# Mask added in VectorE's maxima pass, and a scatter and a gather of the experts moved four blocks later

**Profiler page.** The page is one execution under the profiler, slowest core; times in us unless marked ns, Lnnn a source line. Parts: engine busy times, 40 slices in busy tenths (PEclk is TensorE's granted clock), DMA queues, the critical chain, the costliest instruction groups (busy, mean ns, idle before and its releaser), DMA issues.

```text
span 1076.2 us, 20493 instructions
## 1 busy us (share of the span) xinstructions
PE 856.6 (80%) x7211; PEld 434.5 (40%) x7237; DVE 627.0 (58%) x1616; ACT 515.8 (48%) x867; POOL 182.7 (17%) x313
## 2 busy tenths in 40 slices
PE   2887898889995649758489996599999945999960
PEld 1232333334443424334323344123333424999960
DVE  1587887666656624254289964365666453555567
ACT  1157786546563303217148775135555523666630
POOL 2231211101100210004012100300000017204114
PEclk8589999989997655577569997579999985999985
DMA  5465542222110130003412200511110051212212
GB/s 126 105 192 168 148 121 69 90 61 62 32 75 1 59 87 21 1 1 100 121 48 74 60 3 1 145 50 39 39 46 2 2 242 61 65 47 75 59 40 71
DMA packets 76072, 75.56 MB, mean 70 GB/s; under 512 B 21376, under 2 KB 65152, under 8 KB 75216
## 3 DMA queue, kind: packets, MB, share of 16 engines
q1 hardware_dynamic: 73504, 67.18, 22.1%
q0 software_dynamic: 2480, 7.21, 2.0%
HBM read 50.66 MB, written 23.13 MB: 69 GB/s over the span
## 4 chain that ended last, share of the span: by engine, by line
PE 67%; DVE 13%; issue 5%; ACT 4%; DMA 4%; POOL 3%; SPq 3%; POOLq 0%; DVEq 0%; ACTq 0%
PE PS L578 14%; PE PS L595 12%; PE PS L638 12%; PE PS L1780 8%; DVE MS L730 4%; PE PS L1790 4%; PE PS L652 3%; PE PS L585 3%; PE PS L326 2%; SPq L825 2%; POOL experts_x L1691 1%; PE PS L173 1%; PE PS L989 1%; PE PS L621 1%; DMA BIG<-MT 1%
## 5 line engine op out<-in xcount | busy, mean ns | idle before, releaser
L730 DVE TENSOR_REDUCE MS<-PS 128x2 f32<-128x512 f32 (+2 forms) x576 | 346.6, 615 | 199.9 <-PE PS L595 134.0
L696 ACT ACTIVATE BIG<-PS 128x1024 f32<-128x1024 f32 (+2 forms) x288 | 260.9, 906 | 191.6 <-PE PS L595 142.3
L578 PE MATMUL PS<-BIG 62*128 62x256 bf16 (+1 forms) x1088 | 225.6, 288 | 83.5 <-DVE MS L730 25.0
L585 PE MATMUL PS<-BIG 64*128 64x256 bf16 (+1 forms) x1088 | 214.3, 275 | 0.0
L638 PE MATMUL PS<-BIG,VA 128*32 128x256 f32 (+1 forms) x2176 | 171.2, 388 | 3.0 <-ACT OT L689 2.2
L578 PEld LDWEIGHTS PS<-BIG 62*128 62x128 bf16 x1088 | 65.6, 96 | 261.9 <-issue 151.1
L1780 PE MATMUL PS<-OT,VA 128*128 128x128 f32 x736 | 97.5, 280 | 0.4 <-ACT OT L1837 0.4
L1780 PEld LDWEIGHTS PS<-OT,VA 128*128 128x128 f32 x736 | 92.2, 197 | 0.6 <-ACT OT L1837 0.6
L794 POOL CAST MB<-MS 128x16 bf16<-128x16 f32 (+1 forms) x72 | 16.0, 222 | 442.2 <-DVE MS L730 335.9
L689 ACT COPY OT<-PS 128x256 f32<-128x256 f32 (+1 forms) x144 | 51.7, 359 | 46.8 <-PE PS L638 46.2
L638 PEld LDWEIGHTS PS<-BIG,VA 128*32 128x32 f32 x2176 | 44.1, 111 | 70.3 <-issue 60.8
(11 more groups left out here) (222 smaller groups left out, 1087.1 us busy)
## 6 DMA issues: line engine op xcount, KB each, us to landing
rows_q<-parts SPq DMA_DIRECT2D x32, 192.0 KB, 2.1
rows_k<-parts SPq DMA_DIRECT2D x32, 192.0 KB, 2.1
BIG<-rows_q SPq DMA_DIRECT2D x64, 96.0 KB
BIG<-rows_k SPq DMA_DIRECT2D x64, 96.0 KB
BIG<-in_ex_w SPq DMA_DIRECT2D x3, 2048.0 KB, 12.0
BIG<-rows_q SPq DMA_DIRECT2D x64, 64.0 KB
BIG<-rows_k SPq DMA_DIRECT2D x64, 64.0 KB
OT<-experts_x SPq DMA_DIRECT2D x46, 64.0 KB
```

The lines of the kernel that those rows point to most:

```text
L578: return nc.tensor.matmul(bank[:, first:first + kw], g.Q6[b.buf][rows, u, qt * P:(qt + 1) * P], g.K6[b.buf][rows, u, 0:kw], start=start, s ...
L585: return nc.tensor.matmul(g.bank[2 * (v % 2) + a][:, core.offset[kt]:core.offset[kt] + n], g.K6[b.buf][rows, v, kt * P:(kt + 1) * P], g.Q6 ...
L696: nc.scalar.activation(g.PT[v // 2 % 2][:, 2 * (v % 2):2 * (v % 2) + 2, 0:w], g.bank2[v % 2][:, :, 0:w], ACT.Exp, scale=SCALE).then_inc(se ...
L730: nc.vector.tensor_reduce(g.MS[:, 0:n, a, u], self.ring_bank["mx", step, a][:, 0:n * w] .rearrange("p (n k) -> p n k", n=n), axis=AX_X, op ...
```

**Starting point.**

| | before |
|---|---|
| time, median of 3 runs | 1075.75 us (1070.54 to 1079.35) |
| profiled execution: time, span | 1077.99 us, 1076.2 us |
| granted clock, mean | 0.832 |
| PE busy | 856.6 us (80%) |
| DVE busy | 627.0 us (58%) |
| ACT busy | 515.8 us (48%) |
| POOL busy | 182.7 us (17%) |
| chain that ended last | PE 67%, DVE 13%, issue 5%, ACT 4%, DMA 4% |

**Reference program.**

```python
v = (values @ Wv.T).reshape(n, -1, H, D)
k = (keys @ Wk.T).reshape(n, -1, H, D)
q = (query @ Wq.T).reshape(n, q_len, H, D)
energy = jnp.einsum('nqhd,nkhd->nhqk', q, k)
energy = jnp.where(mask == 0, jnp.float32(-1e+20), energy)
attn = jax.nn.softmax(energy / np.sqrt(D), axis=3)
out = jnp.einsum('nhqk,nkhd->nqhd', attn, v).reshape(n, q_len, E)
return out @ Wo.T + bo
...
logits = jnp.einsum('bth,eh->bte', x, router_w) + router_b
topv, topi = jax.lax.top_k(logits, TOP_K)
gates = jax.nn.softmax(topv, axis=-1)
...
w = jnp.sum(gates * (topi == e), axis=-1)
h = jax.nn.silu(jnp.einsum('bth,fh->btf', x, gw)) * jnp.einsum('bth,fh->btf', x, uw)
y = jnp.einsum('btf,hf->bth', h, dw)
return (acc + y * w[..., None], None)
```

**Modification.**

`matrix_bias` is false for the core with the batch mask, so TensorE adds no mask to the maxima's banks there (it still adds it on the side of the exponentials). VectorE's one `tensor_reduce` over 128x512 becomes two `tensor_tensor_reduce` over 128x256 (one for each tile of queries), which add the mask from SBUF, negate, and accumulate the minimum; the full result goes to scratch (`core_x1.sums`). In the experts, the scatter of the second half of the tokens now waits until four blocks are done (`BEGUN`), and the gather of the first half until 27 blocks are stored instead of 23.

```diff
@@ -461,6 +461,10 @@
             return (g.mask_k if transposed else g.mask_q)[:, b.no * 2 * S:(b.no + 1) * 2 * S]
         return self.bias[1 if transposed else 0]
 
+    def matrix_bias(self, a):
+
+        return self.bias is not None and not (self.bias == "batch")
+
     def biased(self, bank):
 
         w = self.nqt * P
@@ -576,7 +580,7 @@
             first = P if core.causal and qt == 1 else qt * core.nqt * P
             kw = P if core.causal and qt == 0 else core.nqt * P
             return nc.tensor.matmul(bank[:, first:first + kw], g.Q6[b.buf][rows, u, qt * P:(qt + 1) * P],
-                                    g.K6[b.buf][rows, u, 0:kw], start=start, stop=core.bias is None)
+                                    g.K6[b.buf][rows, u, 0:kw], start=start, stop=not core.matrix_bias(a))
 
         def scores(b, v, a, kt, start):
 
@@ -601,10 +605,10 @@
                 bank = self.ring(pe, ("mx", step, a), self.mx_done.at(2 * step + a + 1))
             for i in range(2):
                 if bm and i < bm.core.nqt:
-                    mx = maxima(bm, bank, u, a, bm.core.nqt - 1 - i, bm.core.bias is None or i == 0)
+                    mx = maxima(bm, bank, u, a, bm.core.nqt - 1 - i, not bm.core.matrix_bias(a) or i == 0)
                 if be and i < be.core.nqt:
                     st = scores(be, v, 1 - a, i, be.core.bias is None or i == 0)
-            if bm and bm.core.bias is not None:
+            if bm and bm.core.matrix_bias(a):
                 mx = add_bias(bm, bank, False)
             if be and be.core.bias is not None:
                 st = add_bias(be, g.bank[2 * (v % 2) + 1 - a], True)
@@ -727,6 +731,14 @@
             n, w = b.core.mx_blocks, P if b.core.causal else b.core.nqt * P
             for a in range(2):
                 dve.wait_ge(*self.mx_ready.at(2 * step + a + 1))
+                if b.core.bias is not None and not b.core.matrix_bias(a):
+                    for qt in range(n):
+                        keys = slice(qt * w, (qt + 1) * w)
+                        last = nc.vector.tensor_tensor_reduce(
+                            b.core.sums[a][:, 2 * qt:2 * qt + 2, :].rearrange("p n d -> p (n d)"), self.ring_bank["mx", step, a][:, keys],
+                            b.core.bias_for(b, False)[:, keys], -1.0, 3e38, ALU.add, ALU.min, g.MS[:, qt, a, u:u + 1])
+                    last.then_inc(self.mx_done.sem, 1)
+                    continue
                 nc.vector.tensor_reduce(g.MS[:, 0:n, a, u], self.ring_bank["mx", step, a][:, 0:n * w]
                                         .rearrange("p (n k) -> p n k", n=n), axis=AX_X, op=ALU.max, negate=True).then_inc(self.mx_done.sem, 1)
 
@@ -1614,6 +1626,8 @@
 
     FILLS = -(-BLOCKS // NT)
 
+    BEGUN = 4
+
     def fill(self, eng, pieces):
 
         g = self.g
@@ -1686,6 +1700,8 @@
         for half in range(2):
             pool.wait_ge(*normed.at(NC // 2 * (half + 1)))
             pool.wait_ge(*self.positions.at(half + 1))
+            if half == 1:
+                pool.wait_ge(*self.y_ready.at(self.BEGUN))
             for n in range(half * NT // 2, (half + 1) * NT // 2):
                 for k in range(2):
                     nc.gpsimd.indirect_dma_start(self.xs, bass.IndirectOffsetOnAxis(ap=self.row[:, k, n:n + 1], axis=0),
@@ -1903,8 +1919,9 @@
         for half in range(2):
             pool.wait_ge(*self.result_rows.at(half + 1))
 
+            done = (half + 1) * self.HB + (0 if half else self.BEGUN)
             for par in range(2):
-                pool.wait_ge(*self.y_out[par].at(16 * (((half + 1) * self.HB + 1 - par) // 2)))
+                pool.wait_ge(*self.y_out[par].at(16 * ((done + 1 - par) // 2)))
             for n in range(half * NT // 2, (half + 1) * NT // 2):
                 for k, y in enumerate((g.V, g.CX)):
                     nc.gpsimd.indirect_dma_start(y[:, n, :], None, self.ys[half],
@@ -2080,6 +2097,7 @@
         split_x1 = Split(g, [dict(kind="psum", w=[g.w("x1_q")], src=xt[c], to=rows_q[0], query=True)
                                     for c in range(NC)], None, NC)
         core_x1 = Core(g, B, 2, bias="batch", extra=zeros)
+        core_x1.sums = g.Y, depths.HN
         router = Router(g)
         post_x1 = Post(g, "px1", core_x1, g.w("x1_o"), bias=True, logits=router.chunk)
         router.stream = post_x1
```

**Forecast.** TensorE was taken to bound the masked core, with VectorE becoming a co-bottleneck just above it after the change. 1075.75 us - 13 (54 steps) + 1 (clock) - 1 (expert rows) gave about 1063 us, range 1051 to 1077.

**Effect.** The edit saved 2.9% of the run time.

The kernel with the change takes 1045.14 us (median of 10 runs, 1035.25 to 1051.81), the one before 1075.63 us. The ratio is 0.9706, with a 95% interval of 0.9668 to 0.9745: the medians lie 30.5 us apart. One of the ten, the 1051.81 us, ran in a slower state that executions of any kernel can fall into, and the ratio leaves it out.

What follows compares the result with a forecast made beforehand.

Steps and rivals of the forecast that it cites:

- TensorE bounds the core, and a mask matmul costs 0.20 us: Masked core: four mask matmuls cost 0.79 us a step; removing two leaves TensorE 2.0 us a step.
- The price of the new pass, 0.98 us a phase: VectorE, masked core: two passes at 0.41 us plus reads at 0.08 us replace one 0.69 us reduction; 1.97 us a step.
- 2.15 us a step, as VectorE and TensorE alternate through two banks: 54 steps with both parts: 2.15 us, above VectorE's 2.1 us; saves 0.24 us a step, 13 us.
- The ten steps of maxima alone gain nothing: Masked core, first ten steps, before any scores: no time saved by the change.
- A later rise of TensorE's clock, +1 us: Masked core: TensorE, thinner in the first ten steps, may reach its higher clock later; 1 us allowed.
- The later scatter and gather, -1 us: Experts: some 1 us of TensorE's 6.6 us wait for rows may go; scatter length and last gather unchanged.
- The way to the other side: Masked core: accumulating passes don't overlap, 2.55 us a step; with a late clock 1087 us; slower by over 1% 0.09.

**Why the prediction was right in its direction and wrong in its size.**

The main cause of the gain is TensorE's time in the masked attention core. That core runs ten steps of maxima alone, 54 steps in which each computes maxima and also the second, transposed scores for ScalarE, and ten steps of those scores alone. The 128 mask matmuls of 512 columns on the maxima's side are gone, and the core shrank from 176.33 to 146.54 us, 29.8 us between two traces, where the medians lie 30.5 us apart. With the mask change alone the kernel took 1048.37 us. With TensorE's matmuls dropped but VectorE's old reduction kept, so that nobody added the mask there, it took 1047.78 us. With the matmuls kept and VectorE's new passes added it took 1075.81 us, as before. The matmuls are the effect. The passes that replace them cost nothing that shows in the 54 steps with both parts (108.23 us, and 107.74 us with the old reduction kept, a difference of the size that the clock's rise makes, see below) and 1.0 us in the ten steps of maxima alone (15.31 us against 14.33 us with the old reduction kept).

The prediction was 1063 us (range 1051 to 1077), a gain of 13 us; the measured gain is 30.5 us. It had the cause and the engine right. What failed is the price of the pass that VectorE takes over, the allowance on top of it, and the ten steps of maxima alone, which were put at nothing. Point by point:

**TensorE bounds the core, and a mask matmul costs 0.20 us: right.** The prediction compared a step of the masked core (2.39 us) with one of the unmasked core (1.60 us), divided by four matmuls, and put TensorE at 2.0 us a step without two of them. Each of those steps has two phases, one head each. The 54 steps with both parts went from 130.14 to 107.23 us, which is 2.41 to 1.99 us a step, 0.21 us for each matmul taken away, although the record of one says 0.39 us. The Trainium skill ("TensorE: Matmul & The Clock Gate", section "Back-to-back issue gap") puts the isolated gap of a 512-column matmul at the high clock at about 216 ns, and the 0.21 us agree. The same section also gives about 131 ns as the sustained spacing in a stream with weight loads, and the measured 212 ns do not agree with that.

**The price of the new pass, 0.98 us a phase: wrong, it is 0.69 us.** This is the first step that failed. The prediction read two accumulating instructions in another stage of the trace, with PSUM and a second operand. Eight of them were 3.3 us busy and their eight accumulator reads 0.6 us, and it added the two, 0.41 and 0.08 us. VectorE's timeline of the kernel before, at those instructions, shows that the sum counts the same time twice:

```profile
354.69 0.48 DVE L1186 SCALAR_TENSOR_TENSOR BIG<-PS,scol,earlier 128x256 f32<-128x256 f32 x1
355.09 0.08 DVE L1186 DVE_READ_ACCUMULATOR BIG<-PS,scol,earlier 128x1 f32 x1
355.09 0.48 DVE L1186 SCALAR_TENSOR_TENSOR BIG<-PS,scol,earlier 128x256 f32<-128x256 f32 x1
```

One starts 0.40 us behind the other with the read inside that distance, which is the 3.3 us for eight; so two would have been 0.81 us. The operation that the change uses is a little shorter still, 0.35 us from start to start (0.42 us recorded against 0.48 us); whether by its operation or by its bf16 mask operand was not separated. At 0.69 us a phase VectorE needs 1.4 us of a 2.0 us step, 1.5 us with the context products, and it idles 20.8 of 110 us.

What this error was worth was measured. With a reduction over 208 more columns in each phase, which brings VectorE to 0.97 us, the kernel took 1054.62 us, 6.3 us more than with the mask change alone. The masked core grew by 7.1 us, 4.1 us of it in the ten steps. So the price explains 6 or 7 of the 18 us by which the prediction was too high.

**2.15 us a step, as VectorE and TensorE alternate through two banks: wrong.** This was an allowance on top of VectorE's 2.1 us, with no row behind it. At the forecast price the step measured 2.06 us, the larger of the two engines' sums (1.94 us of passes and the added reduction and about 0.1 us of context products on VectorE, 2.0 us on TensorE) and no handover that shows. The difference, 0.09 us over 54 steps, is 5 us. With VectorE at 2.06 us and TensorE at 2.0 us a step, two banks hid the handover here.

**"The ten steps of maxima alone gain nothing": wrong, they gain 6.6 us.** Before the first scores, the stage has only maxima. The prediction set VectorE's new price of about 2 us a step against the old pace, and did not ask what set that pace. TensorE's timeline of the kernel before shows it:

```profile
688.61 0.60 PE L578 MATMUL PS<-BIG 62*128 62x256 bf16 x2
689.15 0.61 PE L595 MATMUL PS<-mask_q,ident_bf 128*128 128x512 bf16 x1
689.69 0.60 PE L578 MATMUL PS<-BIG 62*128 62x256 bf16 x2
690.23 0.61 PE L595 MATMUL PS<-mask_q,ident_bf 128*128 128x512 bf16 x1
```

TensorE starts two maxima matmuls or one mask matmul every 0.54 us without a gap, 1.08 us a phase and 2.16 us a step: it ran at the 1.2 GHz level there, where the mask matmul is recorded with 0.61 us instead of 0.39 us, and it was the bound in these steps too. The next lines cover the ten steps, before and after: start and end, length, busy time of TensorE (matmuls, then weight loads), VectorE, ScalarE and GpSimd with their instructions, the granted clock, and the DMA share and rate.

```profile
686.50:708.40 21.90, 20.95 (x62) 4.76 (x66) 13.17 (x19) 0.36 (x1) 1.39 (x5) 0.50 0.38 104
685.20:700.50 15.30, 11.73 (x44) 2.58 (x46) 14.16 (x77) 0.36 (x1) 1.39 (x5) 0.50 0.58 151
```

The granted clock is 0.50 in both. TensorE fills the steps before (20.95 of 21.90 us), VectorE the steps after (14.16 of 15.30 us). The same stretch in the kernel after, on TensorE and on VectorE:

```profile
688.21 1.29 PE L582 MATMUL PS<-BIG 62*128 62x256 bf16 x4 [0.18 <-DVE MS L737]
689.69 1.30 PE L582 MATMUL PS<-BIG 62*128 62x256 bf16 x4 [0.18 <-DVE MS L737]
```

```profile
687.37 0.42 DVE L737 CUSTOM_DVE_ANT_0 Y<-PS,mask_q 128x256 f32<-128x256 f32 x1
...
688.85 0.42 DVE L737 CUSTOM_DVE_ANT_0 Y<-PS,mask_q 128x256 f32<-128x256 f32 x1
```

A step is 1.48 us now, and it is VectorE that sets it: its passes follow each other almost without a gap, and TensorE waits for them. The ten steps take 15.31 us instead of 21.89 us. Even at the forecast price they took 19.42 us, so 2.5 us of gain were overlooked apart from the price. These steps also bear on the range: 2.0 us a step instead of 2.39 us over 54 steps is 21 us, which gives some 1055 us, an estimate from the prediction's own terms: without a gain in the ten steps even its best case stays 10 us above the measured time.

**A later rise of TensorE's clock, +1 us: not in the trace of this change, but in others without the mask matmuls.** In the kernel before, the matmuls shorten to their length at 2.4 GHz at 711.68 us, 3.3 us behind the first scores. In the kernel after, they do so at 704.02 us, 3.6 us behind the first scores, although TensorE was thinner in the ten steps.

```profile
703.48 0.61 PE L599 MATMUL PS<-mask_k,ident_bf 128*128 128x512 bf16 x1
704.02 0.28 PE L582 MATMUL PS<-BIG 62*128 62x256 bf16 x1
...
704.34 0.39 PE L599 MATMUL PS<-mask_k,ident_bf 128*128 128x512 bf16 x1
```

In the other two traces with the mask matmuls this came 4.4 us behind the first scores, in the other four without them 4.6, 5.5, 6.6 and 6.7 us. The last is that of the mask change alone, whose first scores are at 705.37 us:

```profile
710.54 0.61 PE L599 MATMUL PS<-mask_k,ident_bf 128*128 128x512 bf16 x1
...
712.38 0.39 PE L599 MATMUL PS<-mask_k,ident_bf 128*128 128x512 bf16 x1
```

A phase there takes 1.08 us before the rise (708.92 to 710.00 us) and 0.65 us behind it (713.27 to 713.92 us), so 3.1 us more at the lower clock cost about 1.2 us, an estimate; the 54 steps took 1.0 us longer than with the whole change (108.23 against 107.23 us). So the term was of the right size, and this trace did not have it. How often a kernel has it is open, with one trace of each. It also bounds what can be read from the 54 steps: differences of about 1 us between two traces can be the clock.

**The later scatter and gather, -1 us: neither shown nor excluded.** With the moves alone the kernel took 1073.54 us, a ratio of 0.9971 with an interval of 0.9935 to 1.0006. The 46 expert blocks took 132.39 and 132.62 us in the two kernels with the moves and 132.10 to 132.84 us in five without them; only the trace of the kernel before had 134.39 us, with its 1 us of waiting for expert rows in the loop. The prediction priced a second wait for expert rows of 0.9 us that the other traces without the moves do not have at that length. The last gather starts behind the last block in both orders, as forecast.

**The way to the other side** needed 1.12 us a phase, two recorded durations and two reads laid end to end. They overlap, and it did not come. Its 1087 us is also 1 to 2 us more than its terms: 0.16 us over 54 steps is 8.6 us, and the late clock was put at 1 us.

Together the terms add up: 10 us more in the 54 steps (3 of the price, 5 of the alternation, 1 of the clock that rose sooner than with the mask change alone, the rest of rounding), 6.6 us in the ten steps and the 1 us allowed for the clock, against the 18 us missed. What stays open is a microsecond or so outside the core.

**What to carry to other kernels.**

Before a matmul is moved to another engine, price it by what it adds to the pace (two cores that differ by it), and price its replacement by the distance between starts of back-to-back instructions in a timeline; neither the recorded duration nor the sum of an operation and its accumulator read is what the engine spends. Where the receiving engine stays below the giving one after the move, the full time of the giving engine is the gain, and an allowance for alternation needs a row that shows one; here it measured nothing. Ask of each stage, the filling steps of a pipeline too, which engine sets its pace, since it can be the same engine at its lower clock.

**What the runs showed of the hardware that was not expected.**

- VectorE instructions here start before the recorded end of the one in front, by an amount that depends on the kind in front: a 128x256 pass with an accumulator is recorded with 0.42 us and spaced 0.35 us, the other accumulating operation 0.48 and 0.40 us, a reduction over 128 columns 0.28 and 0.20 us, and a context product (a 128x128 multiplication from PSUM) 0.39 and 0.23 us. The accumulator read of 0.08 us lies in the shadow of the next instruction.
- With the mask matmuls gone from the maxima's side, TensorE's clock rose 3.6 to 6.7 us behind the first scores in five traces, and 3.3 to 4.4 us in the three traces with them.
- The masked core started between 680.3 and 690.2 us in the eight traces, although no kernel here changed anything ahead of it. Spans of two traces therefore differ by more than several of the effects measured, and only stretches cut at the same points were compared.
